# Eight wide f16 products with unused results in three quarters of the recurrent steps

**Trace summary.** One profiled execution on the slowest core, in us unless ns is written; L12 is line 12 of the kernel. 1 busy time (PEld: TensorE's weight loads), 2 busy tenths in 40 slices (PEclk: granted clock), 3 DMA queues, 4 the chain that ended last, 5 costly groups with the idle time before them and its releaser, 6 DMA issues. The chain is left out here.

```text
span 4635.0 us, 153297 instructions
## 1 busy us (share of the span) xinstructions
PE 4076.3 (88%) x62327; PEld 2672.8 (58%) x62327; DVE 2212.6 (48%) x10841; ACT 1616.6 (35%) x6146; POOL 1354.2 (29%) x4976
## 2 busy tenths in 40 slices
PE   6579999999999999999999998487784999999994
PEld 3457777777777777777777775332222444444441
DVE  3456555555565555655655553135534222222224
ACT  2323444444444444444444443324441112121210
POOL 0123444445444444454444444301110000000000
PEclk8555555555555555555555555589986899999996
DMA  1000000000000000000000000000000100000000
GB/s 60 2 3 3 3 3 3 3 3 3 3 3 3 3 3 3 3 3 3 3 3 3 3 3 2 1 1 1 1 1 0 37 18 18 18 18 18 18 0 18
DMA packets 30519, 35.33 MB, mean 8 GB/s; under 512 B 12873, under 2 KB 27026, under 8 KB 29842
## 3 DMA queue, kind: packets, MB, share of 16 engines
q1 hardware_dynamic: 29842, 25.89, 1.7%
HBM read 23.79 MB, written 2.10 MB: 6 GB/s over the span
## 5 line engine op out<-in xcount | busy, mean ns | idle before, releaser
L1217 PE MATMUL lstm_z<-h_parts,lstm_Wh_low 128*128 128x2 f16 x16384 | 748.6, 167 | 228.9 <-DVE h_parts L1499 207.4
L1217 PEld LDWEIGHTS lstm_z<-h_parts,lstm_Wh_low 128*128 128x128 f16 x16384 | 656.6, 108 | 470.5 <-DVE h_parts L1499 434.6
L1425 ACT ACTIVATE cell_and_gates<-z_gfi,unscale 128x12 f32<-128x12 f32 x1024 | 311.4, 304 | 1256.8 <-DVE z_gfi L1479 1256.8
L1223 PE MATMUL lstm_z<-h_parts,lstm_Wh_high 128*128 128x4 f16 x16384 | 690.1, 166 | 1.4 <-DVE h_parts L1502 0.6
L1223 PEld LDWEIGHTS lstm_z<-h_parts,lstm_Wh_high 128*128 128x128 f16 x16384 | 595.4, 104 | 3.0 <-DVE h_parts L1502 1.9
L1613 POOL TENSOR_SCALAR cell_and_gates<-half_cell 128x4 f32<-128x4 f32 x1024 | 230.4, 225 | 1227.2 <-DVE half_cell L1492 1223.0
L1064 PE MATMUL up_psum<-rT,expert_w 128*128 x1024 | 476.7, 598 | 0.0
L1071 PE MATMUL down_psum<-gelu_weighted,expert_w 128*128 128x512 f32 x1024 | 470.8, 592 | 0.0
L1479 DVE TENSOR_REDUCE z_gfi<-lstm_z 128x12 f32<-128x24 f32 x1024 | 183.0, 179 | 551.8 <-PE lstm_z L1223 549.2
L1119 DVE TENSOR_TENSOR gelu_weighted<-gelu,weight_in_rows 128x512 f32<-128x512 f32 x256 | 176.7, 692 | 561.3 <-ACT gelu L1096 561.3
L1096 ACT ACTIVATE gelu<-up_psum,expert_b 128x512 f32<-128x512 f32 x256 | 175.1, 687 | 674.2 <-PE up_psum L1064 674.1
(11 more groups left out here) (296 smaller groups left out, 6730.4 us busy)
## 6 DMA issues: line engine op xcount, KB each, us to landing
expert_w<-in_L_ffn_w_dram SPq DMA_DIRECT2D x16, 1024.0 KB, 7.3
x_rows<-in_x_dram SPq DMA_DIRECT2D x2, 1024.0 KB, 6.7
out_dram<-out_rows SPq DMA_DIRECT2D x2, 1024.0 KB, 4.4
lstm_Wh<-in_L_cond_Wh_dram SPq DMA_DIRECT2D x1, 1024.0 KB, 9.8
lstm_Wx<-in_L_cond_Wx_dram SPq DMA_DIRECT2D x1, 1024.0 KB, 10.4
w_qkv<-in_L_ffn_w_qkv_dram SPq DMA_DIRECT2D x1, 768.0 KB
rnn_Wh<-in_L_cond_Wh_dram SPq DMA_DIRECT2D x1, 256.0 KB, 8.6
six_projections<-in_L_attn_Wk_dram SPq DMA_DIRECT2D x1, 256.0 KB
```

Source lines behind the costliest of these rows:

```text
L1217: pe.matmul(bank[:, 4 * n:4 * n + B], low[:, k, at_w:at_w + 128], parts(k)[:, 0], start=False, stop=False, skip_group_check=True)
L1223: mm = pe.matmul(bank[:, 4 * n:4 * n + 2 * B], high[:, k, at_w:at_w + 128], parts(k), start=False, stop=True, skip_group_check=True)
L1425: act.activation(c.gates[n % 2][:, 4:16], c.z[:], ACT.Sigmoid, scale=c.unscale[:, 0:1]).then_inc(c.s_sig, 1)
```

**Starting point.**

| | before |
|---|---|
| time, median of 2 runs | 4628.3 us (4626.44 to 4630.16) |
| profiled execution, its own time | 4636.69 us |
| span of its trace | 4635.0 us |
| PE busy | 4076.3 us (88%) |
| DVE, ACT, POOL busy | 2212.6, 1616.6, 1354.2 us |
| mean granted clock of TensorE | 0.658 |
| 200 to 2800 us: granted clock | 0.50 |

**Computes.**

```python
def step(carry, xz_t):                        # LSTM, 1024 steps, batch 2, H = 256
    prev_h, prev_c = carry
    z = xz_t + prev_h @ Wh
    ai, af, ao, ag = jnp.split(z, 4, axis=1)
    next_c = sigmoid(af) * prev_c + sigmoid(ai) * tanh(ag)
    next_h = sigmoid(ao) * jnp.tanh(next_c)
...
def step(S, inp):                             # delta rule, 8 heads of 32, two updates per token
    g, a_t, b_t, k_t, v_t, q_t = inp
    bS = jnp.einsum('bhk,bhkv->bhv', b_t, S)
    S = jnp.exp(g)[..., None] * S + a_t[..., None] * bS[:, :, None, :] + k_t[..., None] * v_t[:, :, None, :]
...
def step(prev_h, xw_t):                       # second recurrence, 1024 steps
    next_h = jnp.tanh(xw_t + prev_h @ Wh)
...
x = x + attn(lstm(x, cond))
x = x + ffn(rnn(x, cond))                     # causal attention, then 8 experts, top 2
```

**Patch.** At the end of a slot, PE gets eight products of 128x128 f16 weights with 512 f16 columns, all from `projections_high`, a tile that is there anyway. They are written to `mix_bank`, a PSUM bank whose contents `mix` uses only in offsets 6 to 13 of its 32; in those slots nothing is added. The results are read by nobody. There are 792 slots with the added products among the 1,024 that have an LSTM step: the first 100, and 692 of the other 924. No other engine gets an instruction.

```diff
@@ -1417,6 +1417,10 @@
                 ci, o = mixed(s)
                 if ci is not None:
                     mix(ci, o)
+                if lstm_step(s) is not None and (ci is None or o < 6 or o >= 14):
+                    for i in range(8):
+                        pe.matmul(c.mix_bank[:], c.wa6[:, 0, i % 2, 0:128], c.wa6[:, 1 + i // 2].rearrange("p k n -> p (k n)"),
+                                  start=True, stop=True, skip_group_check=True)
```

**Predicted.** PE was taken to bound slots with added products: about +360 us over 792 slots, +70 us for clock returns, about 30 us given back, in sum +400 us. Predicted 5030 us, range 4800 to 5350 us.

**After the run.** Slower: a run takes 17.7% more time than it did.

| | before | with the change |
|---|---|---|
| time, median | 4628.3 us | 5447.66 us (5447.28 to 5448.05) |
| span of the trace | 4635.0 us | 5445.6 us |
| PE busy | 4076.3 us | 5079.7 us |
| mean granted clock | 0.658 | 0.868 |

The ratio is 1.177, with a 95% interval of 1.174 to 1.179: 819 us more. DVE, ACT and POOL were busy for about as long as before (2228.4, 1615.8 and 1361.3 us).

What follows compares the result with a forecast made beforehand.

Steps and rivals of the forecast that it cites:

- That the full clock would be granted: Recurrent block: the added products stream long rows densely, so PE was expected to get the full clock instead of 0.50.
- That the kernel would be slower, with PE as the limit: Slots with added products become bound by PE, 2.9 to 3.2 us; slower by over 2% was given 0.85.
- The size of a wide product: Added products on PE: half an f32 record's 0.45 us, written 0.21 us; eight take 1.7 us at 2.4 GHz.
- How PE's own work shrinks: PE's own 2.45 us per slot shrinks to 1.2 to 1.5 us; 3.05 us slots, about +360 us over 792.
- The quiet slot that the forecast read: Slot around 2005.73 to 2007.21: 1.48 us from gate sum to next weight loads, PE's other work finished at about 2007.13.
- The price of the clock's return: After slots without products, each of some 29 returns costs about one slot at half clock, 2.5 us more, +70 us.
- What the empty slots would give back: Among the 232 slots without products, the first ones were expected to give back about 30 us.
- A clock that stays at 0.50: Slow-side rival in the recurrent block: 792 x 3.4 us come on top, about 7300 us; no separate chance given.
- a full clock with slots of 2.6 us: Fast-side rival: own work 0.9 us, the 232 others 2.0 us, about 4490 us; faster by over 2% given 0.06.

**Why the prediction was wrong.**

**The main cause of the outcome.** Eight wide products need 1.74 us of PE per slot. The other work of PE (its own work) at full clock still takes 1.43 or 1.64 us in a quiet slot, in turn, so that the slots become 3.17 and 3.38 us where the cycle from PE over DVE and ACT back to PE had needed 2.32 us. (A quiet slot is one in which PE has only the 40 small products of the two recurrences and the 8 or 16 f32 records of the delta rule, and no work for a chunk of 32 steps.) With four wide products in every slot the quiet slots took 2.30 and 2.52 us and the kernel 4723 us, 1.02 times before; with eight in every slot it took 5495 us. So what is paid in a quiet slot is only what PE holds beyond the cycle's 2.32 us, and eight products go 0.85 and 1.06 us beyond it. Of the 811 us more in the span, about 145 us are the late return of the clock after the slots without products. Nearly all the rest, 40.7 us in the first 100 slots and 625.5 us in the 691 later ones, is what PE's own and added work take beyond the old length of the slots at full clock.

**That the full clock would be granted: right.** It was 1.00 in slots with the products, against 0.50 before, except for the first slots after each stretch without them. Eight products of 8 columns instead of 512 left it at 0.50 and cost 55 us, so it was the long rows that raised the clock here.

**That the kernel would be slower, with PE as the limit: right.** In the quiet slot PE runs without a gap and h is ready 1.4 us before PE comes to it.

**The size of a wide product: right, by a small slip.** Half the 0.45 us of an f32 record was forecast. That is 0.225 us and not the 0.21 us that was written and summed to 1.7 us for eight; 1.74 / 8 = 0.2175 us was measured, so both are close. The Trainium skill, "TensorE: Matmul & The Clock Gate", section "Wait — 56ns, not 53.3ns?", gives 215.7 ns start to start for 512 columns at 2.4 GHz; the trace agrees with 217.5 ns.

**How PE's own work shrinks: the step that failed.** The prediction took PE's busy share of 94% for 2.45 us of work in a slot and let the doubled clock cut it to 1.2 to 1.5 us, for a slot of 3.05 us. With eight products in every slot, the clock at 1.00, the 691 slots that the change fills behind the first 100 took 2390.9 / 691 = 3.46 us, 0.905 us more than their 2.555 us before, where 0.45 us more were forecast. Less the wide products' 1.74 us that is 1.72 us of other work, above the forecast even of 1.5 us. The rows show why: the 40 small products with 2 or 4 columns took 1.16 us at the clock of 0.50 and 1.08 us at 1.00 (29 and 27 ns each), while eight f32 records of the delta rule went from 0.43 to 0.24 us. So half of a 2.32 us slot hardly followed the clock. The same page and section of the Trainium skill says that start-to-start never drops below about 25 ns however small a product is; the 27 ns agree with it. The slots with products were forecast to take 360 us more and took 40.7 + 625.5 = 666 us more at full clock, so this term is short by 306 us. The busy share had been misread as well: it counts the pipe's latency (a small product is 164 ns busy and starts 27 ns behind the last one), so it neither measures PE's time in a slot nor may be scaled by the clock. The quiet slot that the forecast read, where PE is done just as h comes, was also only one of two kinds; in the other kind PE had stood idle for 0.51 us.

**The price of the clock's return: mis-sized.** It was set at 2.5 us for each of 29 returns, 70 us in all. It cost 145 us, the difference that filling the empty slots made in the others, or 5.0 us per return. The clock did not come back in one slot: three slots of 7.11, 5.32 and 4.93 us on average stood where full clock gives 4.22, 4.01 and 4.11 us.

**What the empty slots would give back: wrong.** 30 us were expected from the first slots at full clock; the 232 slots took 654.6 us against 658.2. The first of the eight slots without products gained 0.59 us on average (2.87 to 2.28), and the second lost 0.47 us (2.67 to 3.14). There PE's weight load waits for a result of POOL, 0.38 us in the kernel before and 0.97 us with the change (one chunk of each):

```profile
2057.70 0.50 PEld L1342 LDWEIGHTS projections<-identity,chunk_k_norm_of_head 128*128 128x128 f32 x2 [0.38 <-POOL chunk_k_norm_of_head L1647]
```

```profile
2413.54 0.50 PEld L1342 LDWEIGHTS projections<-identity,chunk_k_norm_of_head 128*128 128x128 f32 x2 [0.97 <-POOL chunk_k_norm_of_head L1651]
```

POOL's two operations for it take 1.04 and 0.29 us in both kernels, so a faster PE only came to this wait earlier. And the clock was at 0.50 some 3 to 6 us after the last wide product, in each of the 29 stretches.

Together the three terms explain the miss: 306 + 75 + 26 = 407 of the 418 us between 5030 and 5448 us. The upper end of the range, 5350 us, was too low for the same reason: the longest slot considered was 3.2 us.

**The rivals.** A clock that stays at 0.50 (about 7300 us) and a full clock with slots of 2.6 us (about 4490 us) did not come true. Even four wide products in every slot, which held the clock at 0.98 to 1.00 from about 300 us on, ended at 4723 us: the full clock alone saved too little, since a quiet slot is limited by DVE and ACT, which take 1.26 us of its 2.32 us at either clock, and by the small products.

**What to carry to other kernels.**

Before adding work to an engine inside a recurrent cycle, measure start to start how long its own instructions hold it in one cycle, and compare own plus added work with the length of the cycle; busy time overstates the first. Here the higher clock shortened products of 2 to 4 columns only from 29 ns to 27 ns each, but f32 products of 128 columns almost by half. Look at more than one step of the cycle, too: half of the quiet slots have room for four wide products, the other half pay 0.20 us for them, and none has room for eight. A stretch of slots without them loses the clock for most of that stretch and for 4 to 15 us after they begin again (2 us after the last).

**What the runs showed of the hardware that was not expected.**

The return of the clock took unequal times. At the start of the block the first eight wide products began at 111.88 us, at half clock, and those of the next slot ran at full clock:

```profile
111.88 3.57 PE L1422 MATMUL mix_products<-projections_high 128*128 128x512 f16 x8
115.24 0.51 PE L1217 MATMUL lstm_z<-h_parts,lstm_Wh_low 128*128 128x2 f16 x12
...
116.12 1.89 PE L1422 MATMUL mix_products<-projections_high 128*128 128x512 f16 x8
```

Later the products began again at 2435.28 us, and two groups of eight passed at half clock (3.62 us each) before the third was taken at a changing clock (2.62 us) and the fourth at full clock (1.90 us):

```profile
2435.28 3.62 PE L1422 MATMUL mix_products<-projections_high 128*128 128x512 f16 x8
...
2441.98 3.62 PE L1422 MATMUL mix_products<-projections_high 128*128 128x512 f16 x8
...
2449.02 2.62 PE L1422 MATMUL mix_products<-projections_high 128*128 128x512 f16 x8
...
2452.91 1.90 PE L1422 MATMUL mix_products<-projections_high 128*128 128x512 f16 x8
```

Over the whole block the 29 chunks alternated almost strictly. At offsets 14, 15 and 16 (the first three slots with products again), 13 of them took about 7.1, 6.7 and 5.9 us, and the 14 between them 7.1, 4.0 and 4.1 us, where 4.0 and 4.1 us are the lengths at full clock. The first chunk took 7.3, 6.9 and 3.9 us, and the last 6.5, 4.0 and 4.1 us. The program is the same in both kinds and so is PE's work at these offsets, so the late return hangs on something that the instructions of the slot do not show. What the chip watches for was not tried and stays open; the average price of 5.0 us per return is what the runs show.
